# Edge sums of a graph layer in two steps: one-hot tiles of 32 nodes in TensorE's four column groups, then a placing product

## The diff under test

The window of 64 nodes of a quad stays. Each of its four chunks now gets a one-hot tile of 32 nodes with an offset of its own inside the window. The tile is the weight operand and the 256 features of the messages are moving, and the four chunks of a quad write to the partitions 0-31, 32-63, 64-95 and 96-127 of one bank. ScalarE copies that bank to SBUF (`sums`), and in the next quad's step TensorE places it with a 128 x 64 tile of ones and zeros that VectorE builds beside the one-hot tiles (`spread_hot`). VectorE then adds the placed window. The offsets are worked out in the preparation. The load of the experts' weights and the clearing of a gate tile move behind the phase for edges that do not fit, and a copy of the windows' starts ahead of that phase goes.

```diff
         def _(sp):
-            sp.wait_ge(s_phase, 3)
+            sp.wait_ge(s_phase, 5)
...
             def agg(first, qpg, g, q):
-                place = q % RQ
-                pe.wait_ge(s_hot, g * qpg + (first + q + 1))
-                pe.wait_ge(s_add, g * qpg + (first + max(q - 1, 0) + 1))
+                place, done = q % RQ, g * qpg + first
+                pe.wait_ge(s_hot, done + (q + 1))
+                pe.wait_ge(s_part, done + (q + 1))
                 pe.wait_ge(s_msg[place], 16 * QC * (qpg // RQ) * g + 16 * QC * ((first + q) // RQ + 1))
+                for c in range(QC):
+                    last = nc.tensor.matmul(ps_agg[HOT * c:HOT * (c + 1), 0, 0:D], onehot[:, place * QC + c, :],
+                                            msg[:, place * QC + c, :], start=True, stop=True)
+                last.then_inc(s_quad, 1)
+                if q:
+                    put(first, qpg, g, q - 1)
+
+            def put(first, qpg, g, q):
+                done = g * qpg + first
+                pe.wait_ge(s_part, done + (q + 2))
+                pe.wait_ge(s_add, done + (q + 1))
                 for k in range(KC):
-                    for c in range(QC):
-                        last = nc.tensor.matmul(ps_agg[:, q % 2, k * WIN:(k + 1) * WIN],
-                                                msg[:, place * QC + c, k * 128:(k + 1) * 128],
-                                                onehot[:, place * QC + c, :], start=(c == 0), stop=(c == QC - 1))
-                last.then_inc(s_quad, 1)
+                    last = nc.tensor.matmul(ps_agg[:, 1, k * WIN:(k + 1) * WIN], sums[:, k * 128:(k + 1) * 128],
+                                            spread_hot[:, q % RQ, :], start=True, stop=True)
+                last.then_inc(s_placed, 1)
...
+                    elif kind == "F":
+                        put(QUADS_BEFORE[stage], QUADS[stage], g, QUADS[stage] - 1)
...
+            def gather_sums(first, qpg, g, q):
+                act.wait_ge(s_quad, g * qpg + (first + q + RQ + 1))
+                act.wait_ge(s_placed, g * qpg + (first + q + 1))
+                nc.scalar.copy(sums[:, :], ps_agg[:, 0, 0:D]).then_inc(s_part, 1)
...
-            p.add(nc.vector.tensor_reduce(out=low_f[:, :], in_=dst_f, op=ALU.min, axis=AX))
-            p.link(nc.vector.tensor_reduce(out=span_f[:, :], in_=dst_f, op=ALU.max, axis=AX))
-            nc.vector.tensor_tensor(out=span_f[:, :], in0=span_f[:, :], in1=low_f[:, :], op=ALU.subtract).then_inc(s_span, 1)
-            nc.vector.tensor_scalar(dst_f, dst_f, low_f[:, 0:1], None, ALU.subtract).then_inc(s_edge_ready, 1)
+            by_chunk = dst_f.rearrange("p (c e) -> p c e", c=QC)
+            p.add(nc.vector.tensor_reduce(out=low_c[:, :], in_=by_chunk, op=ALU.min, axis=AX))
+            p.link(nc.vector.tensor_reduce(out=span_c[:, :], in_=by_chunk, op=ALU.max, axis=AX))
+            p.link(nc.vector.tensor_reduce(out=low_f[:, :], in_=low_c[:, :], op=ALU.min, axis=AX))
+            p.link(nc.vector.tensor_scalar(lim_f[:, :], low_f[:, :], float(WIN - HOT), None, ALU.add))
+            p.link(nc.vector.tensor_scalar(low_c[:, :], low_c[:, :], lim_f[:, 0:1], None, ALU.min))
+            p.link(nc.vector.tensor_tensor(out=span_c[:, :], in0=span_c[:, :], in1=low_c[:, :], op=ALU.subtract))
+            p.add(nc.vector.tensor_reduce(out=span_f[:, :], in_=span_c[:, :], op=ALU.max, axis=AX))
+            p.link(nc.vector.tensor_scalar(off_c[:, :, :], low_c[:, :].unsqueeze(2).broadcast_to([NQ, QC, HOT]),
+                                           low_f[:, 0:1], None, ALU.subtract))
+            nc.vector.tensor_tensor(out=by_chunk, in0=by_chunk, in1=low_c[:, :].unsqueeze(2).broadcast_to([NQ, QC, ER]),
+                                    op=ALU.subtract).then_inc(s_edge_ready, 1)
+            dve.sem_inc(s_span, 1)
+            dve.wait_ge(s_place, 1)
+            nc.vector.tensor_scalar(place_i[:, :], place_i[:, :], HOT - 1, None, ALU.bitwise_and).then_inc(s_place, 1)
+            dve.wait_ge(s_place, 2)
+            nc.vector.tensor_copy(place_f[:, :], place_i[:, :]).then_inc(s_place, 1)
...
             def build(place, c0):
                 for c in range(QC):
-                    last = nc.vector.tensor_scalar(onehot[:, place * QC + c, :], win_iota[:, :], rel_g[:, c0 + c:c0 + c + 1],
-                                                   w_g[:, c0 + c:c0 + c + 1], ALU.is_equal, ALU.mult)
-                last.then_inc(s_hot, 1)
+                    nc.vector.tensor_scalar(onehot[:, place * QC + c, :], win_iota[:, 0:HOT], rel_g[:, c0 + c:c0 + c + 1],
+                                            w_g[:, c0 + c:c0 + c + 1], ALU.is_equal, ALU.mult)
+                nc.vector.tensor_scalar(spread_hot[:, place, :], win_iota[:, :], off_g[:, c0 // QC:c0 // QC + 1], None,
+                                        ALU.is_equal).then_inc(s_hot, 1)

             def quad(first, qpg, g, q):
                 if q < qpg:
                     dve.wait_ge(s_quad, g * qpg + (first + q + AHEAD + 1))
+                    if first + q + AHEAD >= RQ:
+                        dve.wait_ge(s_placed, g * qpg + (first + q + AHEAD - RQ + 2))
                     build((q + AHEAD) % RQ, q * QC)
-                if not q:
-                    return
-                q -= 1
+                if q:
+                    add_window(first, qpg, g, q - 1)
+
+            def add_window(first, qpg, g, q):
...
-                dve.wait_ge(s_quad, g * qpg + (first + q + RQ + 1))
+                dve.wait_ge(s_placed, g * qpg + (first + q + 2))
                 dve.wait_ge(s_add, g * qpg + (first + q + 1))
                 nc.vector.tensor_tensor(out=w, in0=w,
-                                        in1=ps_agg[:, q % 2, 0:KC * WIN].rearrange("p (k n) -> p k n", k=KC),
+                                        in1=ps_agg[:, 1, 0:KC * WIN].rearrange("p (k n) -> p k n", k=KC),
                                         op=ALU.add).then_inc(s_add, 1)
...
-            nc.vector.tensor_copy(low_all.rearrange("p (q j) -> p q j", j=QC),
-                                  low_row[:, 0, 0:NQ].unsqueeze(2).broadcast_to([1, NQ, QC])).then_inc(s_low_all, 1)
-            hold(dve, "vector", s_low_all, 1)
...
             dve.wait_ge(s_phase, 5)

+            nc.vector.memset(gate_pad[:, :, :], 0.0)
             mix(FINISH, 0, None, Groups(0, NG - 1), Links(dve, s_finish))
```

More of the change, by code:

```diff
@@ L89, in gps_layer_kernel @@
     WIN = 64
+    HOT = 32
     ER = 128
@@ L213, in gps_layer_kernel @@
         raw = sb("raw", [128, RAW, KC, D])
+        off_c = raw[0:NQ, 0, 0, 0:QC * HOT].rearrange("p (c n) -> p c n", c=QC)
+        low_all = raw[0:1, 1, :, :].rearrange("p c n -> p (c n)")[:, 0:NCH]
         rb1_sb = sb("rb1_sb", [128, 1])
@@ L231, in gps_layer_kernel @@
         low_f = sb("low_f", [NQ, 1])
+        lim_f = sb("lim_f", [NQ, 1])
+        low_c = sb("low_c", [NQ, QC])
+        span_c = sb("span_c", [NQ, QC])
+        place_i = sb("place_i", [128, 1], I32)
+        place_f = sb("place_f", [128, 1])
+        off_all = sb("off_all", [128, NQ + AHEAD])
+        off_g = sb("off_g", [128, QMAX])
         span_f = sb("span_f", [NQ, 1])
@@ L239, in gps_layer_kernel @@
         src_g = sb("src_g", [ER, 2 * RING], I32)
-        ring, ring_at = region("ring", max(RING * (D + WIN), 2 * XW))
+        ring, ring_at = region("ring", max(RING * (D + HOT) + RQ * WIN, 2 * XW))
         msg = ring[0:ER, 0:RING * D].rearrange("p (c n) -> p c n", c=RING)
-        onehot = ring[0:ER, RING * D:RING * (D + WIN)].rearrange("p (c n) -> p c n", c=RING)
+        onehot = ring[0:ER, RING * D:RING * (D + HOT)].rearrange("p (c n) -> p c n", c=RING)
+        spread_hot = ring[:, RING * (D + HOT):RING * (D + HOT) + RQ * WIN].rearrange("p (c n) -> p c n", c=RQ)
         cols_sb, cols_at = region("cols", (4 * KC + H1) * GN)
@@ L267, in gps_layer_kernel @@
         rowC = row_tiles(2)
-        low_all = rows_sb[0:1, 0:NCH]
         vg_sb, values_at = region("values", TG * KC * 129)
@@ L278, in gps_layer_kernel @@
         gate_pad = sb("gate_pad", [ER, TG, 128])
+        sums = gate_pad[:, 1:1 + KC, :].rearrange("p a n -> p (a n)")
         win_iota_i = gate_pad[:, 0, 0:WIN].bitcast(I32)
@@ L306, in gps_layer_kernel @@
         s_edge_tr = sem("s_edge_tr")
-        s_low_all = sem("s_low_all")
         s_low_in, s_low_tr, s_span = sem("s_low_in"), sem("s_low_tr"), sem("s_span")
@@ L328, in gps_layer_kernel @@
         s_add = sem("s_add")
+        s_part, s_placed = sem("s_part"), sem("s_placed")
+        s_off_tr, s_off = sem("s_off_tr"), sem("s_off")
+        s_place = sem("s_place")
         s_v1 = sem("s_v1")
@@ L491, in _ @@
             nc.gpsimd.iota(win_iota_i, pattern=[[1, WIN]], base=0, channel_multiplier=0).then_inc(s_ident, 1)
+            nc.gpsimd.iota(place_i[:, :], pattern=[[1, 1]], base=0, channel_multiplier=1).then_inc(s_place, 1)
             nc.gpsimd.memset(b3_sb[:, :], 0.0).then_inc(s_ident, 1)
@@ L541, in _ @@
             pool.wait_ge(s_phase, 3)
```

(70 more changed lines are left out.)

## What the kernel has to compute

```python
def gnn(x, edge_src, edge_dst, edge_w, w_self, w_neigh):   # x 3125 x 256, 50000 edges, sorted by edge_dst
    msgs = edge_w[:, None] * x[edge_src]
    x_neigh = jax.ops.segment_sum(msgs, edge_dst, num_segments=3125)
    out = x @ w_self.T + x_neigh @ w_neigh.T
    return out / jnp.maximum(norm(out), 1e-12)

xn = layernorm(x)
x = x + gnn(xn, ...) + linear_attention_mix(xn)            # the mix: 8 heads, two layer norms, a hidden layer
x = x + mixture_of_experts(layernorm(x))                   # 6 experts of 256 x 256, 2 of them weighted by a router
```

## Where the time went without the edit

| what | before |
|---|---|
| time, median of 3 runs | 1017.48 us |
| the profiled execution | 1019.14 us, span 1017.1 us |
| PE busy | 899.8 us (88%) |
| PEld (weight loads) busy | 796.8 us (78%) |
| DVE (VectorE) busy | 545.2 us (54%) |
| ACT (ScalarE) busy | 364.7 us (36%) |
| POOL (GpSimd) busy | 434.6 us (43%) |
| chain that ended last | PE 50%, POOL 22%, issue 13%, DVE 9% |

### Its profile

One profiled execution on the slowest core, in us unless ns is written; L12 is line 12 of the kernel. 1 busy time (PEld: TensorE's weight loads), 2 busy tenths in 40 slices (PEclk: granted clock), 3 DMA queues, 4 the chain that ended last, 5 costly groups with the idle time before them and its releaser, 6 DMA issues.

```text
span 1017.1 us, 17854 instructions
## 1 busy us (share of the span) xinstructions
PE 899.8 (88%) x5509; PEld 796.8 (78%) x5509; DVE 545.2 (54%) x1706; ACT 364.7 (36%) x920; POOL 434.6 (43%) x474
## 2 busy tenths in 40 slices
PE   1589888879999989989979869689999999999996
PEld 0266666776988977977978758579999999999995
DVE  6724444452555635535533796755655555555554
ACT  1512111113222212212211324245665576575663
POOL 3577777777777777777772631300000000000000
PEclk9999999678999979979979979569999999999998
DMA  7654444333333333333331220100000000000000
GB/s 180 195 170 132 141 136 120 104 106 104 107 105 103 103 104 102 103 106 102 106 104 37 83 63 12 31 1 2 1 26 0 20 6 0 25 0 0 25 0 25
DMA packets 39392, 73.47 MB, mean 72 GB/s; under 512 B 8188, under 2 KB 24732, under 8 KB 39361
## 3 DMA queue, kind: packets, MB, share of 16 engines
q0 software_dynamic: 18816, 51.41, 17.1%
q1 hardware_dynamic: 17375, 18.20, 6.2%
q10 hardware_dynamic: 3170, 3.48, 1.2%
HBM read 63.46 MB, written 6.40 MB: 69 GB/s over the span
## 4 chain that ended last, share of the span: by engine, by line
PE 50%; POOL 22%; issue 13%; DVE 9%; DMA 2%; ACT 2%; SPq 1%; POOLq 0%; DVEq 0%; ACTq 0%
POOL ring L528 22%; PE ps_big L742 13%; PE ps_row L742 9%; PE ps_agg L742 7%; PE ps_big L702 7%; PE ps_agg L612 6%; PE ps_tr L742 2%; PE ps_row L765 2%; PE ps_row L711 1%; PE ps_big L669 1%; DMA ring<-xn_rows,src_g 1%; ACT el_e L991 1%; DVE resid L1270 1%; PE ps_row L689 1%; DVE st_all L1022 1%
## 5 line engine op out<-in xcount | busy, mean ns | idle before, releaser
L528 POOL DMA_INDIRECT ring<-xn_rows,src_g x392 | 379.8, 969 | 126.8 <-issue 121.9
L612 PEld LDWEIGHTS ps_agg<-ring 128*128 128x128 f32 x1568 | 207.3, 210 | 49.9 <-issue 35.7
L612 PE MATMUL ps_agg<-ring 128*128 128x64 f32 x1568 | 208.7, 291 | 32.9 <-DMA ring<-xn_rows,src_g 32.8
L988 ACT ACTIVATE hidden_hl<-ps_big,eb_sb 128x376 fp32r<-128x376 f32 x120 | 69.2, 577 | 118.2 <-PE ps_big L742 118.2
L1069 DVE TENSOR_SCALAR ring<-win_iota,rel_g,w_g 128x64 f32<-128x64 f32 x404 | 101.6, 335 | 0.7
L742 PE MATMUL ps_row<-ew_hl,hidden_hl 128*125 128x256 f32 x480 | 88.5, 282 | 1.0 <-DVE resid L1346 1.0
L742 PEld LDWEIGHTS ps_row<-ew_hl,hidden_hl 128*125 128x125 f32 x480 | 73.0, 185 | 3.0 <-DVE resid L1346 3.0
L742 PE MATMUL ps_big<-hidden_hl,ew_hl 128*128 128x376 f32 x360 | 69.2, 341 | 5.4 <-DVE hidden_hl L1333 5.4
L1348 DVE SCALAR_TENSOR_TENSOR resid<-ps_row,gates_g,resid 125x256 f32 x120 | 57.9, 483 | 23.5 <-PE ps_row L742 23.4
L991 ACT ACTIVATE el_e<-ps_big,eb_sb 128x376 f32<-128x376 f32 x120 | 68.2, 568 | 0.0
L637 PE MATMUL ps_big<-mix_w,cols 128*125 128x512 f32 x100 | 54.4, 671 | 15.5 <-DMA cols<-arena 15.5
(11 more groups left out here) (202 smaller groups left out, 1592.6 us busy)
## 6 DMA issues: line engine op xcount, KB each, us to landing
ring<-xn_rows,src_g POOLq DMA_INDIRECT x392, 2.7
raw<-in_ew SPq DMA_DIRECT2D x18, 256.0 KB, 2.6
cols<-arena SPq DMA_DIRECT2D x5, 625.0 KB, 4.3
resid<-in_x SPq DMA_DIRECT2D x5, 560.0 KB
out_rows<-resid SPq DMA_DIRECT2D x5, 375.0 KB
xn_rows<-cols SPq DMA_DIRECT2D x3, 560.0 KB
out_rows<-resid SPq DMA_DIRECT2D x5, 250.0 KB
xn_rows<-rows SPq DMA_DIRECT2D x2, 560.0 KB
```

The source lines that it names most:

```text
L528: nc.gpsimd.indirect_dma_start(out=msg[:, c, :], out_offset=None, in_=xn_dram[:, :], in_offset=bass.IndirectOffsetOnAxis(ap=src_g[:, half ...
L612: last = nc.tensor.matmul(ps_agg[:, q % 2, k * WIN:(k + 1) * WIN], msg[:, place * QC + c, k * 128:(k + 1) * 128], onehot[:, place * QC + c ...
L988: nc.scalar.activation(hi[:, m, at:at + width], bank, ACT.Relu, bias=bias)
```

## On the chip

About level: a run takes 0.30% more time than it did.

| what | before | after |
|---|---|---|
| time, median of 11 runs | 1017.76 us (1016.0 to 1018.62) | 1021.32 us (1018.92 to 1022.16) |
| ratio, 95% interval | | 1.0030 (1.0021 to 1.0039): 0.3% slower |
| span of the profiled execution | 1017.1 us | 1019.3 us |
| PE busy | 899.8 us | 846.2 us |
| PEld busy | 796.8 us | 674.0 us |

TensorE was relieved of 54 us and the kernel became slower.

What follows compares the result with a forecast made beforehand. The prediction took GpSimd's gathers to set the pace while edges are gathered. From 1017.5 us it added 1.6 for preparation, subtracted 2.5 behind the last gathers and added 0.5 for a colder TensorE: 1017.1, stated as 1017.0 us, range 1013.5 to 1022.0.

Steps and rivals of the forecast that it cites:

- The step that failed: Edge gathering: GpSimd's gathers set the pace, so four gathers take 5.1 us whatever TensorE does; TensorE's savings become waiting.
- The sum: Whole kernel: 1017.5 + 1.6 - 2.5 + 0.5 = 1017.1 us, stated as 1017.0 us.
- The preparation: VectorE's work on destinations before the layer norm and first gather: 1.6 us longer, moving every gather.
- The column groups: TensorE's four narrow products per quad: about 0.5 us side by side, otherwise 1.76 us; about 1 us per quad with placing.
- the slower end: Edge passes: four tiles run one after another, a quad costs 2.2 us, TensorE sets the pace: about 1027 us; slower 0.22.
- Behind the gathers: After the last gathers: the last three quads save about 2.5 us; the quad ahead of them gains nothing.
- a colder TensorE: Behind the last gathers: TensorE, colder after the change, gives back perhaps 0.5 us of the saving.

## Looking back

### Why the prediction was wrong

The prediction was 1017.0 us, practically no difference; the kernel became 3.6 us slower by the medians (1017.76 to 1021.32 us) and 3.1 us by the ratio (1.0030, interval 1.0021 to 1.0039).

**The main cause.** GpSimd's gathers set the pace up to 544 us, and the change lengthened some of them. In each of the first five passes VectorE adds a bias, b2, to 1280 columns (1.48 us). A gather that starts while this runs ends only 0.8 us behind it, so it takes up to 2.26 us instead of 0.95 us. The change puts VectorE behind the gathers: VectorE waits for the placed sums of a quad, TensorE places these behind the next quad's products, and in four of the five passes these products wait for a gather to land (between 60 and 180 us TensorE waited 23.6 us for gathers, before 7.4 us). So the addition starts 0.2 to 0.3 us ahead of the next gather, nearly the worst place, in pass after pass; before, it followed ScalarE and met the gathers at changing places, some only near its end (gathers of 1.10 to 2.26 us). The five gathers lose 5.6 us where they lost 3.4 us. With the additions left out of both kernels, the changed one took 0.9975 of the kernel before and the unchanged one 0.9972: of the 3.1 us between them 0.3 us are left (-0.8 to 1.3 us).

The Trainium skill, "SBUF — State Buffer", section "Who interferes with whom", says that a VectorE instruction with two inputs in SBUF contends with a GpSimd instruction that reads SBUF, and that the order of issue decides which of the two is blocked. The trace agrees: the addition ran from 99.71 to 101.19 us, and the gather that started at 99.90 us ended at 102.00 us, 0.81 us behind the addition's end. The same section infers that such an addition leaves the making of a gather's descriptors alone; here the gather is held all the same, and the measurement decides.

**The step that failed** was that a quad of four gathers takes 5.1 us "whatever TensorE does". Gathers hardly waited for TensorE (0.9 us in all after, 1.8 us before), but what TensorE releases holds them up: the pace was taken as a constant of GpSimd, although the trace before held gathers of 2.26 and 1.88 us beside VectorE's long addition (the longest of all took 3.12 us, the median 0.95 us), and the change moves the moment at which VectorE comes to it. The sum therefore had no term for longer gathers, and they measured 2.0 us: from the first start to the last 501.5 us for 499.5 us.

**The preparation** was right in the trace: the longer working out of the offsets, ahead of the first gather, was put at 1.6 us; VectorE reached the layer norm's reciprocal root 1.70 us later (24.32 for 22.62 us), and the first gather started 1.4 us later. With the old preparation back in the changed kernel the first gather stood at 41.01 us again. What this is worth in time the runs give only loosely: 0.7 us with the additions in place and 1.2 us without them, both within the intervals, and +4.0 us (2.3 to 5.5; 2.9 us by the medians) when the preparation alone was put into the kernel before. That is as much as the whole change cost and stays unexplained, so how much time a later first gather costs by itself is open.

**The column groups** were right: a quad's four narrow products cost 0.57 us up to the next one (547.83 to 548.40 us) and not the 1.76 us of four in a row, and with the placing a quad takes 1.07 us up to the next product, for 1.73 us before; about 1 us was forecast. The Trainium skill, "TensorEngine Tiling (Array Packing)", section "Key Properties", says that tiles in different places of the array work in parallel; this trace agrees. So the slower end that the prediction feared, four tiles in a row with TensorE setting the pace at 1027 us, did not come; the kernel became slower in another way.

**Behind the gathers** the saving was put at 2.5 us for the last three quads, less 0.5 us for a colder TensorE; from the last gather's start to the first projection it was 1.56 us (24.49 for 26.05 us). The three quads took 2.71 us for 5.19 us, each up to the next product, with one placing left for later: 2.5 us saved. The lower clock took back 0.6 us in one group of products (2.00 us for 1.43 us, at a granted clock of 0.58 of full speed from 532 to 540 us, before 0.86); the quad ahead of the three and small gaps took the rest. In these traces preparation and saving nearly cancel, as the sum said. The later load of the experts' weights costs nothing that the runs show: started early again, the ratio was 1.0028 (1.0014 to 1.0042).

### What to carry to other kernels

Where gathers made by GpSimd set the pace, as here, look at three things: when the first starts, which are lengthened, and what lies behind the last. Look at the longest gathers and at what VectorE runs when they start; a change that makes VectorE wait for gathers can also fix the moment at which its long instructions meet the next one. Work taken off an engine that has slack comes back as waiting (80.0 us for 32.8 us here), and what is added to do it can still cost (the first gather came 1.4 us later).

### What the hardware showed unexpectedly

A gather can lose more than its own length, 2.10 for 0.95 us, to one VectorE addition of 1.48 us with both inputs in SBUF. A short instruction of this kind holds it too: in the kernel before, the instruction with the inputs el_e and el_r ran 0.42 us from 99.93 us, and the gather that started at 100.03 us took 1.14 us and ended 0.82 us behind it. Also, halving the one-hot tiles hardly relieved VectorE: four of 32 columns take 0.92 us, four of 64 columns took 0.98 us, in these rows of the changed kernel and the kernel before:

```profile
94.53 0.92 DVE L1132 TENSOR_SCALAR ring<-win_iota,rel_g,w_g 128x32 f32<-128x32 f32 x4
```

```profile
96.32 0.98 DVE L1069 TENSOR_SCALAR ring<-win_iota,rel_g,w_g 128x64 f32<-128x64 f32 x4
```
